# q kept as two float32r parts instead of three bfloat16 parts, with the split shared between three engines

**Trace summary.** One profiled execution on the slowest core, in us unless ns is written; L12 is line 12 of the kernel. 1 busy time (PEld: TensorE's weight loads), 2 busy tenths in 40 slices (PEclk: granted clock), 3 DMA queues, 4 the chain that ended last, 5 costly groups with the idle time before them and its releaser, 6 DMA issues.

```text
span 2082.6 us, 24030 instructions
## 1 busy us (share of the span) xinstructions
PE 1643.3 (79%) x5635; PEld 952.0 (46%) x5635; DVE 1426.7 (69%) x2720; ACT 948.8 (46%) x3673; POOL 1142.3 (55%) x1322
## 2 busy tenths in 40 slices
PE   0388883078888898898988884766599999999998
PEld 0133331046666666666666663332244444444443
DVE  9899997789889898888988881444433444344441
ACT  6111110349999999999999993222000000000000
POOL 2000000178878787878878750000677777777772
PEclk9999986589999999999999996999799999999999
DMA  3212212264656556565565621333677777777773
GB/s 126 55 62 74 64 61 83 79 187 140 192 156 189 165 163 186 162 195 161 169 175 166 196 90 42 111 120 107 202 218 220 214 215 214 214 214 209 212 207 100
DMA packets 129602, 318.42 MB, mean 153 GB/s; under 512 B 38126, under 2 KB 38376, under 8 KB 129446
## 3 DMA queue, kind: packets, MB, share of 16 engines
q0 software_dynamic: 70240, 229.93, 38.4%
q1 hardware_dynamic: 59206, 86.80, 13.4%
HBM read 280.81 MB, written 35.86 MB: 152 GB/s over the span
## 4 chain that ended last, share of the span: by engine, by line
PE 35%; DVE 28%; DMA 18%; issue 13%; SPq 2%; DVEq 1%; POOL 1%; ACT 0%; another core or an unknown queue 0%; PEld 0%; POOLq 0%; ACTq 0%
PE sums L710 10%; PE wide L738 8%; PE wide L666 8%; PE sums L801 7%; DMA nodes<-x 7%; DMA node<-h2tab 5%; DMA out<-node 4%; DVE arena L940 4%; DVE arena L939 4%; DVE nodes L1228 2%; DVE nodes L1174 1%; DVE nodes L1219 1%; DVE node L1117 1%; DVE q_win L1035 1%; DVE q_win L1033 1%
## 5 line engine op out<-in xcount | busy, mean ns | idle before, releaser
L534 ACT ACTIVATE nodes<-arena,nodes 128x64 f32<-128x64 f32 x2840 | 682.7, 332 | 0.0
L449 POOL DMA_INDIRECT arena<-ktab,idx x425 | 423.0, 995 | 184.0 <-issue 114.5
L449 POOL DMA_INDIRECT arena<-h2tab,idx x425 | 445.7, 1049 | 140.3 <-issue 133.4
L666 PE MATMUL wide<-w_sb,node 128*125 128x512 f32 x1000 | 474.4, 624 | 39.9 <-DVEq L1051 36.2
L710 PE MATMUL sums<-nodes,oh 128*125 128x260 f32 x1768 | 461.8, 403 | 42.5 <-DVE nodes L1174 42.5
L710 PEld LDWEIGHTS sums<-nodes,oh 128*125 128x125 f32 x1768 | 338.7, 196 | 118.2 <-DVE nodes L1174 54.3
L801 PE MATMUL sums<-arena,oh 128*125 128x512 f32 x850 | 373.1, 597 | 8.6 <-DMA arena<-h2tab,idx 8.6
L738 PE MATMUL wide<-q_win,node 125*128 125x512 bf16 x1275 | 311.4, 382 | 6.3 <-issue 6.3
L666 PEld LDWEIGHTS wide<-w_sb,node 128*125 128x125 f32 x1000 | 191.8, 198 | 268.7 <-issue 259.0
L614 ACT ACTIVATE node<-wide 128x500 f32<-128x500 f32 x51 | 28.8, 586 | 583.3 <-PE wide L787 583.3
L1219 DVE TENSOR_TENSOR nodes<-wide,arena 128x1024 f32<-128x1024 f32 (+1 forms) x225 | 258.6, 1158 | 12.3 <-PE wide L738 11.6
(11 more groups left out here) (185 smaller groups left out, 1236.0 us busy)
## 6 DMA issues: line engine op xcount, KB each, us to landing
node<-node_tab SPq DMA_DIRECT2D x27, 531.2 KB
q_win<-qtab SPq DMA_DIRECT2D x26, 375.0 KB
qtab<-q_win SPq DMA_DIRECT2D x25, 375.0 KB
arena<-ktab,idx POOLq DMA_INDIRECT x425, 5.6
arena<-h2tab,idx POOLq DMA_INDIRECT x425, 4.5
node<-h2tab SPq DMA_DIRECT2D x26, 250.0 KB
nodes<-x SPq DMA_DIRECT2D x1, 6250.0 KB
ktab<-node SPq DMA_DIRECT2D x25, 250.0 KB
```

Of the source, the lines that this page charges most:

```text
L449: gp.indirect_dma_start(rows[:, b, t, :], None, tab, bass.IndirectOffsetOnAxis(ap=idx[:, b, t:t + 1], axis=0)).then_inc(s["rows_in"][b][PA ...
L534: last = act.activation(msgs[:, t, h // HH, h % HH * DH:(h % HH + 1) * DH], rows[:, 1 - b, t, h * DH:(h + 1) * DH], ACT.Copy, scale=den_in ...
L666: last = pe.matmul(out, ncol[:, b, c, :], w_sb[:, w, c, :], start=start and c == 0, stop=stop and c == KC - 1)
```

**Starting point.**

| | before |
|---|---|
| time, median of 3 runs | 2084.9 us (2082.82 to 2084.95) |
| profiled execution | 2084.46 us |
| its span | 2082.6 us |
| busy in the span: PE, DVE, ACT, POOL | 1643.3, 1426.7, 948.8, 1142.3 us |
| 205 to 320 us (sort with q and k): PE, DVE busy of 115 | 94.2, 105.1 us |
| 640 to 960 us (attention): PE, DVE, ACT, POOL busy of 320 | 281.7, 281.5, 308.3, 259.7 us |
| granted clock of PE in 205 to 320, 640 to 960 | 0.91, 0.97 |
| the six DVE operations of q and k, 25 windows | 17.3, 17.3, 17.1, 16.9, 16.7, 10.7 us |
| DVE: the sort's last steps end, decoding of chunk 0 | 374.4, 405 us |
| node_tab store, issue to landing | 3.3 us |

**Computes.**

```python
h = relu(layernorm(x))
q = (h @ Wq + bq).reshape(N, 64, 8); k = (h @ Wk + bk).reshape(N, 64, 8)
scores = einsum('edh,edh->eh', q[rows], k[cols])          # rows = src, cols = dst
ex = exp(scores - segment_max(scores, rows)[rows])
attn = ex / segment_sum(ex, rows)[rows]
x = x + segment_sum(attn * k[cols], rows) @ Wo + bo
h = relu(layernorm(x))
agg = segment_sum(h[src], dst) / max(in_degree, 1)
x = x + h @ W1.T + b1 + agg @ W2.T + b2
```

**Modification.** q is stored as two float32r parts. PE adds both biases as one more bfloat16 product (a matrix of ones with three bfloat16 parts of each bias, made once by POOL). ACT copies k and the first part of q out of PSUM, and DVE makes the second part with one subtraction. The transposed one-hot matrix and the q window of attention become float32r, so the spreading takes two products and not three. x is loaded in two pieces by the queues of SyncE and ACT, the biases ahead of it. The tables of the first list are made in the middle of the sort, ahead of the first transposes of its last but one phase, and Wo and W1T are loaded at the end of attention, since the sorted node numbers now lie in that buffer.

```diff
@@ -57,7 +57,7 @@
             return nc.dram_tensor(name, shape, dt).ap()
 
 
-        qtab, ktab, h2tab = dram("qtab", [N, SPLIT, D], BF16), dram("ktab", [N, D]), dram("h2tab", [N, D])
+        qtab, ktab, h2tab = dram("qtab", [N, SPLIT, D]), dram("ktab", [N, D]), dram("h2tab", [N, D])
         attn_tab = dram("attn_tab", [N, D])
         sorted_tab = [dram(f"sorted_tab{j}", [128 * COLS + 2, 1], I32) for j in range(2)]
...
@@ -81,12 +81,13 @@
         LEFT = MSG + 3 * 2 * D
         sc, res = (nodes[:, LEFT + k * CT * H:LEFT + (k + 1) * CT * H].rearrange("p (h t) -> p h t", h=H) for k in range(2))
         w_sb = sb("w_sb", [128, 2, KC, D])
+        with ExitStack() as under_node:
+            ohT = under_node.enter_context(nc.sbuf_tensor("ohT", [128, 2, CAP], F32R))[0:WIN, :, :]
         node = sb("node", [128, 4352])
         nrow = node[0:WIN, 0:1024].rearrange("p (b d) -> p b d", b=2)
         ncol = node[:, 1024:2024].rearrange("p (b c n) -> p b c n", b=2, c=KC)
         nout = node[0:WIN, 2024:4072].rearrange("p (b k d) -> p b k d", b=2, k=2)
-        ohT = node[0:WIN, 0:CAP].bitcast(BF16).rearrange("p (b e) -> p b e", b=2)
-        near = node[0:WIN, CAP:2 * CAP].bitcast(F16).rearrange("p (b e) -> p b e", b=2)
+        near = w_sb[0:WIN, :, :, :].rearrange("p k c d -> p (k c d)")[:, 0:CAP].bitcast(F16).rearrange("p (b e) -> p b e", b=2)
         oh = sb("oh", [128, 2, CT, WIN])
...
@@ -104,15 +105,22 @@
         from_left = scratch[0:H, ROWS_AT + 256:ROWS_AT + 256 + 2 * 129].rearrange("p (b n) -> p b n", b=2)
         from_right = scratch[0:H, ROWS_AT + 514:ROWS_AT + 514 + 129]
         assert ROWS_AT + 514 + 129 <= 2 * HALF
+        spot = oh[:, 0, :, :].rearrange("p t n -> p (t n)")
+        BR = 65
+        bias_row, bias_part = (spot[0:BR, k * D:(k + 1) * D].bitcast(BF16).rearrange("p (j d) -> p j d", j=2) for k in range(2))
+        ones_b = spot[0:BR, 2 * D:2 * D + 64].bitcast(BF16)[:, 0:WIN]
         oh_sum = junk[:, 0, 0:2 * WIN].rearrange("p (b n) -> p b n", b=2)
-        q_win = sb("q_win", [WIN, 2, SPLIT, D], BF16)
-        q_parts = q_win
-        sides = q_win[:, :, :, :].rearrange("p b k d -> p (b k d)")[:, 0:SIDES * EI].rearrange("p (n i) -> p n i", n=SIDES)
+        with ExitStack() as under_parts:
+            q_win = under_parts.enter_context(nc.sbuf_tensor("q_win", [WIN, 2, SPLIT, D], F32R))
+        q_parts = sb("q_parts", [WIN, 2, SPLIT, D], F32R)
+        sides = q_parts[:, :, :, :].rearrange("p b k d -> p (b k d)").bitcast(BF16)[:, 0:SIDES * EI].rearrange("p (n i) -> p n i", n=SIDES)
         acc = sb("acc", [WIN, D])
         win_out = sb("win_out", [WIN, D])
         bias = (acc, win_out)
...
@@ -192,7 +201,9 @@
         load5 = [sem("load5_0"), sem("load5_1")]
         store5 = sem("store5")
 
-        QK_TURNS = NW - 3
+        X_HALF = 10
+        BIAS_STEPS = 14 + 2 + 6 + 6 + 4
+        QK_TURNS = [NW - 3, NW - 2, NW - 1]
         KEY_TURNS = [(238, 1), (251, 0), (271, 0), (286, 0)]
 
...
@@ -302,23 +313,19 @@
         def _(sp):
             for b in range(2):
                 sp.dma_start(ends[:, b, :], io["src" if b == 0 else "dst"].rearrange("(p i) -> p i", i=EI)).then_inc(ends_in, 16)
-            sp.dma_start(x_sb[:, :, :], io["x"].rearrange("(t p) d -> p t d", p=WIN)).then_inc(x_in, 16)
+            for k, n in enumerate(("bq", "bk")):
+                sp.dma_start(bias[k][:, :], io[n].partition_broadcast(WIN)).then_inc(bias_in, 16)
+            sp.dma_start(x_sb[:, 0:X_HALF, :], io["x"].rearrange("(t p) d -> p t d", p=WIN)[:, 0:X_HALF, :]).then_inc(x_in[0], 16)
             for k, n in enumerate(("Wq", "Wk")):
                 sp.dma_start(w_sb[:, k, :, :], io[n].rearrange("(c p) d -> p c d", p=128)).then_inc(w_in, 16)
-            for k, n in enumerate(("bq", "bk")):
-                sp.dma_start(bias[k][:, :], io[n].partition_broadcast(WIN)).then_inc(bias_in, 16)
 
             def store_qk(t, b, i):
                 hold(sp, "sp", s1["out_ready"], t + 1)
-                sp.dma_start(qtab[bass.ds(t * WIN, WIN), :, :], q_parts[:, b, :, :]).then_inc(store1[b], 16)
+                sp.dma_start(qtab[bass.ds(t * WIN, WIN), :, :], q_parts[:, b, :, :].bitcast(F32)).then_inc(store1[b], 16)
                 sp.dma_start(ktab[bass.ds(t * WIN, WIN), :], nout[:, b, 1, :]).then_inc(store1[b], 16)
                 hold(sp, "sp", store1[b], i * 32 + 32)
                 sp.sem_inc(s1["out_free"], 1)
             pairs(sp, NW, store_qk)
-
-            sp.wait_ge(s1["sum_ready"], NW)
-            for k, n in enumerate(("Wo", "W1T")):
-                sp.dma_start(w_sb[:, k, :, :], io[n].rearrange("(c p) d -> p c d", p=128)).then_inc(w_in, 16)
 
             def store_table(j):
                 hold(sp, "sp", sort_ready, j + 1)
...
@@ -363,6 +370,9 @@
                 given(sp, g >= LAG, lambda: store_window(g, g + 1, g + 1))
 
             def attend_last(g, b, i):
+                hold(sp, "sp", at["pk_free"], g + 3)
+                for k, n in enumerate(("Wo", "W1T")):
+                    sp.dma_start(w_sb[:, k, :, :], io[n].rearrange("(c p) d -> p c d", p=128)).then_inc(w_in, 16)
                 sp.wait_ge(at["pk_in"][1 - b], (i + b) * 80 + 80)
                 for n in range(LAG):
...
@@ -441,6 +451,24 @@
             gp.wait_ge(pool_step, 9 + 1 + 2 + 2)
             gp.sem_inc(consts, 1)
 
+            done = 14
+
+            def alone(ins):
+                nonlocal done
+                done += 1
+                ins.then_inc(pool_step, 1)
+                gp.wait_ge(pool_step, done)
+            alone(gp.memset(bias_row, 0.0))
+            alone(gp.memset(ones_b, 1.0))
+            gp.wait_ge(bias_in, 32)
+            for n in range(3):
+                for j in range(2):
+                    alone(gp.tensor_copy(bias_part[:, j, :], bias[j][0:BR, :]))
+                    alone(gp.tensor_copy(bias_row[32 * n:32 * n + 1, j, :], bias_part[32 * n:32 * n + 1, j, :]))
+                    if n < 2:
+                        alone(gp.tensor_tensor(bias[j][0:BR, :], bias[j][0:BR, :], bias_part[:, j, :], ALU.subtract))
+            assert done == BIAS_STEPS
+
             def gather(s, tab, g, b, first=0, end=CT):
                 hold(gp, "pool", s["idx_ready"], g + 1)
                 for t in range(first, end):
...
@@ -522,7 +551,25 @@
 
             norm(var_ready, 1, s1)
 
-            ahead(act, NW, 1, lambda t, b, i: (relu(t, b, i, s1), turned(t, b, i, s1, 2)), lambda t, b, i: None)
+            def row(t):
+                relu(t, t % 2, t // 2, s1)
+
+            def cols(t):
+                turned(t, t % 2, t // 2, s1, 2)
+
+            row(0)
+            cols(0)
+            row(1)
+            for t in range(NW):
+                if t + 1 < NW:
+                    cols(t + 1)
+                if t + 2 < NW:
+                    row(t + 2)
+                act.wait_ge(s1["out_free"], t + 1)
+                act.wait_ge(s1["k_ready"], t + 1)
+                act.activation(nout[:, t % 2, 1, :], wide[t % 2][0:WIN, D:2 * D], ACT.Copy)
+                act.wait_ge(s1["sum_ready"], t + 1)
+                act.activation(q_parts[:, t % 2, 0, :], wide[t % 2][0:WIN, 0:D], ACT.Copy).then_inc(part_ready, 1)
 
 
...
@@ -673,21 +721,27 @@
                 pe.wait_ge(s1["row_ready"], t + 1)
                 to_cols(t, b, s1)
 
-            def qk(t, b, i):
-                pe.wait_ge(s1["col_ready"], t + 1)
-                pe.wait_ge(s1["sum_free"], t + 1)
-                product(wide[b][0:WIN, 0:D], b, 0)
-                product(wide[b][0:WIN, D:2 * D], b, 1).then_inc(s1["sum_ready"], 1)
+            def with_bias(t, k):
+
+                out = wide[t % 2][0:WIN, k * D:(k + 1) * D]
+                product(out, t % 2, k, stop=False)
+                return pe.matmul(out, ones_b, bias_row[:, k, :], start=False, stop=True)
+
+            pe.wait_ge(pool_step, BIAS_STEPS)
             qk_cols(0, 0, 0)
             for t in range(NW):
                 if t + 1 < NW:
                     qk_cols(t + 1, (t + 1) % 2, (t + 1) // 2)
-                if t >= QK_TURNS:
-                    if t == QK_TURNS:
+                if t in QK_TURNS:
+                    if t == QK_TURNS[0]:
                         pe.wait_ge(tot_free, 1)
-                    turn_keys(t - QK_TURNS)
-                qk(t, t % 2, t // 2)
-            turn_keys(NW - QK_TURNS)
+                    turn_keys(t - QK_TURNS[0])
+                pe.wait_ge(s1["col_ready"], t + 1)
+                if t >= 2:
+                    pe.wait_ge(s1["out_ready"], t - 1)
+                with_bias(t, 1).then_inc(s1["k_ready"], 1)
+                with_bias(t, 0).then_inc(s1["sum_ready"], 1)
+            turn_keys(len(QK_TURNS))
 
             count = chunk_count_after(pe, 0)
...
@@ -997,17 +1051,15 @@
 
             for k in range(1, CB - 1):
                 inner_phase(k)
-            dve.wait_ge(x_in, 16)
-            with dve.Fori(0, NW) as t:
-                dve.bn_stats(stats[:, bass.ds(t, 1), :].rearrange("p a k -> p (a k)"),
```

(74 more changed lines are left out.)

**Forecast.** The prediction took the vector engine, then TensorE, to pace the sort, and score waits on a nearly always busy vector engine to bound attention. Sum: 2085 - 21 - 16 - 9 + 15 = 2054 us, range 2028 to 2086.

**Outcome.** Run time stayed within half a per cent, up by 0.49%.

The changed kernel took 2096.56 us (median of 32 runs, 2085.41 to 2112.0); the kernel before took 2085.92 us beside it (2080.01 to 2097.89, 32 runs). The ratio is 1.0049, 95% interval 1.0036 to 1.0062: about 10 us slower, where 31 us less were forecast.

The account below looks back on a forecast made before the run.

Parts of the forecast that it names:

- The first stage was to win 37 us: Before attention: sort 21 us less, and 16 us less between the last key and the first load.
- attention was to lose 6 us: Attention: 9 us less from TensorE freed by fewer q products, 15 us more from the four-byte one-hot.
- a q product less per tile frees TensorE: Attention: two q products of 0.22 us instead of three cut VectorE's score waits, 9 us less at most.
- The one-hot with four bytes an element: Attention: writing the transposed one-hot takes 1.34 us instead of 0.78, 0.56 us in each of 26 chunks, 15 us more.
- The rival that was named: Attention: float32r product takes two passes, 0.43 us; attention loses about 50 us, total 2110 us; slower by over 0.2%: 0.13.
- the sort was to end 21 us earlier: Sort: vector work falls from 96 to about 17 us, TensorE paces at about 8 us per window, end near 352 us.
- the whole wait of 6.9 us: Sort: the wait for x, 6.9 us, counted as part of the 21 us less.
- The tables in the middle of the sort: Behind the sort: tables of 18 us leave the path, a node store of 3.3 us is waited for; 16 us less.

**Why the prediction was wrong.**

The forecast was 31 us faster; the kernel is 0.49% slower, some 10 us. The first stage was to win 37 us and won 24; attention was to lose 6 us and lost 32.

**The main cause of the outcome is TensorE's clock in attention, behind an idle time that the change lengthened.** The changed kernel takes longer to write the transposed one-hot, which stands ahead of the first messages, and makes the first q products faster, so TensorE waits longer for these messages: 2.69 us in one typical chunk, where it waited 1.36 us. Behind that wait it runs at the lower level for a while: eight message sums take 2.91 us instead of 2.02, the next q products 2.23 us instead of the 1.29 us of the group behind them, and VectorE, which otherwise hardly waits, stands 1.27 us in that chunk. The granted clock of attention fell from 0.97 to 0.90. With four superfluous q products per chunk put ahead of that idle time, and nothing else changed, attention went from 854.7 to 828.6 us, and the whole kernel from 0.49% slower than the kernel before to 1.1% faster (2065.8 us against 2089.5 us). So filling this idle time gave back 26 of the 32 us lost in attention. The Trainium skill, in "TensorE: Matmul & The Clock Gate", section "What's actually happening", says that TensorE is throttled by default and that its own activity releases the throttle; the trace agrees, in that the same instructions are slow right behind the idle time and at full speed some products later (2.23 us and then 1.29 us for four q products).

**The step that failed: a q product less per tile frees TensorE, "which is worth at most those waits, some 9 us".** The waits meant are those of VectorE for q products. The forecast took TensorE's speed as given and had no term for what follows when it has less to do. Less work ahead of a wait is a longer wait, and with the low clock behind it VectorE's waits for q products rose from 9.1 us to 23.0 us in 21 chunks instead of going away. With bfloat16 parts and only the third product left out, attention took 826.4 us instead of 823.4 us: even alone, the saved product brought nothing.

**The one-hot with four bytes an element was priced at 0.56 us a chunk and took 0.66 us more (1.44 us against 0.78).** That size was nearly right, 17 us in 26 chunks where 15 us were forecast, and VectorE's busy time as a whole rose by 8.9 us only. But the write also delays the first messages, a term that the forecast put at nothing. Written with four bytes, with three bfloat16 products as before, it alone took attention from 823.4 us to 854.2 us; 12 us of that are more busy time of VectorE, the rest is waiting. With the superfluous products in the idle time, attention was 6.2 us above that of before, as much as the forecast's sum for it, but that is luck: VectorE's waits for q products did fall by some 8 us (3.1 us against 11.6 us in all of attention), while its wait for the segment ends had grown by some 13 us, which nobody had counted. The Trainium skill, in "VectorE: DVE Perf Modes", section "What auto-detection actually checks", says that a single-source operation in SBUF gets the fourfold mode only if every tensor is 16-bit, else at most the twofold one; the durations of 2176 elements here, 0.78 us and 1.44 us, agree with a step of that kind.

**A second idle time was overlooked.** Near the end of a chunk TensorE waits for VectorE again, and that wait grew from 2.2 to 3.4 us. With bfloat16 parts it was 3.6 us when only the third product was left out and 2.2 us when only the one-hot was written with four bytes, so it comes from the q products, which end sooner. Eight message sums and then small transposes stand behind it, and VectorE waits for these: 13.1 us in 21 chunks instead of 5.2 us. The superfluous products didn't reach this place (14.6 us in 20 chunks), and what filling it would give was not tested.

**The rival that was named, two passes for a float32r product (0.43 us), did not come.** A product took 0.28 us, against 0.22 us in bfloat16, the time that the forecast had used for both. Two of them instead of three of bfloat16 save 0.18 us per pair of tiles and not 0.43 us. The slower product did not cause the loss: with four more of them per chunk the kernel was faster.

**In the first stage the sort was to end 21 us earlier and ended 8.4 us earlier (364.4 us against 372.9).** The forecast let TensorE set the pace, with 8 us per window, and left the store of a window out. But the store of a window, now 500 KB of q and 250 KB of k, takes 8.45 us from issue to landing, the next is issued only then, and ACT copies k only when a buffer has been stored: ACT waited 163.5 us for that queue, and the windows came every 9 us. With the bfloat16 formats put back (375 KB of q per window, its third part zero) the stores took 7.7 us, and attention began 15 us earlier still, at 390.5 us instead of 405.7 us. And x, with the biases ahead of it on the queues, landed 2.7 us later than before (65.85 us against 63.12), where the whole wait of 6.9 us was to go. In both kernels the queues together moved some 128 GB/s for most of the time before x landed, so a second queue brought no more; at that rate the 500 KB of the biases take an estimated 4 us. That the order of the loads is the reason was not tested.

**The tables in the middle of the sort brought what was forecast, 16 us.** From the last cast of the keys to the first one-hot it is 16.2 us instead of 32.3.

The buffers that moved and the later load of Wo and W1T did no harm: with the bfloat16 formats put back and all else kept, attention took 823.4 us, and the kernel 2049.7 us, 1.7% less than the kernel before beside it (95% interval 1.4 to 2.1%). But the third part of q is zero there and not computed, so this is no time for a kernel of the same accuracy.

What stays open is what exactly decides how often the clock falls. Of the 24 chunks between the first and the last, these had slow message sums behind the first idle time (eight of them in 2.5 us or more, where 2.02 us is full speed):

| kernel | idle time, us | chunks with slow sums |
|---|---|---|
| before | 0.7 to 1.7 | 0 of 24 |
| changed | 1.7 to 3.0 | 21 of 24 |
| changed, superfluous products | 0.8 to 1.9 | 1 of 24 |
| bfloat16 formats | 0.7 to 1.7 | 0 of 24 |
| those, one-hot of four bytes | 1.3 to 2.2 | 15 of 24 |
| those, third product left out | 1.6 to 2.6 | 10 of 24 |

At this place no idle time of up to 1.8 us was followed by slow sums, each of 2.5 us or more was, and between 1.9 and 2.4 us both occurred, so there the length of the idle time alone does not decide it.

**What to carry to other kernels.**

Before taking work from TensorE, look at the wait behind that work: where it waits for another engine already, the saved time only lengthens the idle time, and if the clock falls, the instructions behind it, on which the others wait, take longer (here eight message sums up to 3.7 us instead of 2.0). A few superfluous products in such a gap are a cheap test, and here a cheap cure. A format that needs fewer parts has to be costed on every engine and queue that writes, stores and reads it; here its wider one-hot and its wider store cost more than the saved product gave.

**What the runs showed of the hardware.**

In the changed kernel, idle times of 2.5 to 3.0 us ahead of the message sums were followed by instructions at the lower clock level in 21 of 21 chunks; in the kernel before, idle times of up to 1.7 us were in none of 24. In between it went either way: behind the second idle time of a chunk, 2.2 us in the kernel before, eight sums were slow in 13 of 25 chunks (2.7 to 3.6 us instead of 1.9). Even 3.6 us there, in the kernel with one product left out, were followed by sums at full speed in 7 of 25. A float32r product of 512 columns went at 0.28 us, its weight load is shown with 306 ns against 140 ns in bfloat16. A store of a window in two pieces, 625 KB together, took 7.7 us from the issue of the second piece to landing, and one of 750 KB 8.45 us, some 0.75 us for 125 KB more.
